# Another order of the work per image, another prelude, and all 32 images written out

**Trace summary.** The page is one execution under the profiler, slowest core; times in us unless marked ns, Lnnn a source line. Parts: engine busy times, 40 slices in busy tenths (PEclk is TensorE's granted clock), DMA queues, the critical chain, the costliest instruction groups (busy, mean ns, idle before and its releaser), DMA issues. The chain is left out here.

```text
span 547.5 us, 9220 instructions
## 1 busy us (share of the span) xinstructions
PE 522.0 (95%) x3171; PEld 308.2 (56%) x3171; DVE 525.3 (96%) x448; ACT 475.8 (87%) x483; POOL 154.5 (28%) x138
## 2 busy tenths in 40 slices
PE   1898999999999999999999999999999999999995
PEld 0454655556555555655555555555555555555553
DVE  4999999999999999999999999999999999999985
ACT  2879999999989999899999999899998999999841
POOL 2313332232333223233322233322223332222320
PEclk9998999999999999999999999999999999999999
DMA  7535999999999999999999999999999999998766
GB/s 277 235 119 157 294 282 276 272 267 280 362 260 313 306 286 281 367 269 304 295 306 286 295 335 251 343 304 271 287 354 279 297 321 275 273 305 222 194 191 258
DMA packets 27959, 152.61 MB, mean 279 GB/s; under 512 B 3488, under 2 KB 3488, under 8 KB 27936
## 3 DMA queue, kind: packets, MB, share of 16 engines
q1 hardware_dynamic: 18576, 102.77, 48.3%
q0 software_dynamic: 8784, 48.98, 45.8%
q10 hardware_dynamic: 576, 0.59, 0.3%
HBM read 100.94 MB, written 51.38 MB: 278 GB/s over the span
## 5 line engine op out<-in xcount | busy, mean ns | idle before, releaser
L841 PE MATMUL even_rows<-parts,w_lhsT 128*128 128x392 f16 (+1 forms) x1536 | 265.8, 329 | 4.3 <-DVE parts L679 1.9
L841 PE MATMUL odd_rows<-parts,w_lhsT 128*128 128x392 f16 (+1 forms) x1536 | 263.3, 327 | 1.9 <-ACT d_sb L430 1.7
L841 PEld LDWEIGHTS even_rows<-parts,w_lhsT 128*128 128x128 f16 x1536 | 150.0, 99 | 105.9 <-issue 6.9
L841 PEld LDWEIGHTS odd_rows<-parts,w_lhsT 128*128 128x128 f16 x1536 | 147.3, 97 | 110.4 <-issue 11.8
L672 DVE SCALAR_TENSOR_TENSOR parts<-plane,norm_scale,parts 128x1568 f16<-128x1568 f32 x111 | 203.5, 1843 | 1.6 <-ACT parts L439 1.5
L349 POOL TENSOR_TENSOR plane<-x 128x756 f32<-128x756 f32 x64 | 97.4, 1522 | 343.3 <-DVE plane L609 115.9
L439 ACT ACTIVATE parts<-plane,norm_scale 128x1568 f16<-128x1568 f32 x111 | 177.7, 1601 | 9.2 <-ACT plane L473 4.9
L478 ACT ACTIVATE junk<-x,negmean 128x3136 f16<-128x3136 f32 x32 | 92.7, 2898 | 0.0
L424 ACT ACTIVATE c_sb<-even_rows,bias_sb,out_scale 128x1568 f32<-128x1568 f32 x32 | 53.1, 1659 | 15.9 <-PE even_rows L841 15.9
L387 POOL DMA_DIRECT2D y<-in_x_dram x61 | 54.2, 988 | 31.2 <-DVE y L689 29.4
L689 DVE SCALAR_TENSOR_TENSOR y<-odd_rows,out_scale,c_sb 128x1568 f32<-128x1568 f32 x31 | 57.4, 1853 | 2.2 <-issue 1.3
(11 more groups left out here) (67 smaller groups left out, 132.9 us busy)
## 6 DMA issues: line engine op xcount, KB each, us to landing
x<-in_x_dram SPq DMA_DIRECT2D x64, 784.0 KB, 12.0
out_dram<-y SPq DMA_DIRECT2D x63, 784.0 KB, 6.2
y<-in_x_dram POOLq DMA_DIRECT2D x61, 784.0 KB, 12.1
out_dram<-y SPq DMA_DIRECT2D x2, 392.0 KB, 3.7
y<-in_L_conv_weight_dram ACTq DMA_DIRECT2D x1, 576.0 KB, 6.5
wp_sb<-in_L_conv_Wp_dram ACTq DMA_DIRECT2D x1, 0.5 KB, 7.6
wn_sb<-in_L_conv_Wn_dram ACTq DMA_DIRECT2D x1, 0.5 KB, 7.9
bias_sb<-in_L_conv_bias_dram ACTq DMA_DIRECT2D x1, 0.5 KB, 7.8
```

The source lines that it names most:

```text
L841: ins = nc.tensor.matmul(product_ps(odd, b, b + 1)[:, 0, r0 - b * BANK_ROWS:r1 - b * BANK_ROWS, :], w_lhsT[:, prod, kh, :], part(img, prod ...
```

**Timings so far.**

| what | value |
|---|---|
| time, median of 3 | 548.46 us (548.22 to 550.05) |
| profiled execution, its own time | 549.22 us |
| its span | 547.5 us |
| TensorE busy | 522.0 us (95%) |
| VectorE busy | 525.3 us (96%) |
| ScalarE busy | 475.8 us (87%) |
| GpSimd busy | 154.5 us (28%) |
| HBM read and written | 100.94 and 51.38 MB |
| instruction DMA (two queues) | 0.18 and 0.10 MB |

**Task.**

```python
# x: (32, 128, 56, 56) f32; weight: (128, 128, 3, 3); Wp, Wn: one scalar each
max_val = max(abs(weight)); delta = 0.05 * max_val        # _quantize, shortened
wq = where(weight > delta, Wp, where(weight < -delta, -Wn, 0))
v = groupnorm(x, G=32, eps=1e-5)                          # mean and variance over 4 channels x 56 x 56
out = x + conv3x3(v, wq, padding=1) + bias
```

**Change tried.** The loop of four slots goes: all slots are written out, for every engine. Within a slot the order of VectorE, ScalarE and TensorE is another: the squares of the next image (not of the one after it) are summed in a slot, VectorE makes plane C of the image two ahead (not three), and `sum_stats` stands between products D and A, behind a wait for the copy of C's result. In the first slot the mean of the second image comes from a small matmul of its own, the weights are turned in another order, and ScalarE copies the last two of them; the warm-up has seven matmuls. GpSimd's first half of plane B waits for plane A in every slot.

```diff
@@ -189,16 +190,8 @@
             q0 = p * N_IMG // X_BUFS
-            def edge_slot(k):
+            for k in range(-1, N_IMG + 1):
                 emit(*[Image(q0, k + d) if 0 <= k + d < N_IMG else None for d in range(-1, ahead)])
-
-            for k in range(-1, X_BUFS):
-                edge_slot(k)
-            with eng.Fori(q0, q0 + N_IMG // X_BUFS - 2) as q:
-                for j in range(X_BUFS, 2 * X_BUFS):
-                    emit(*[Image(q, j + d) for d in range(-1, ahead)])
-            for k in range(N_IMG - X_BUFS, N_IMG + 1):
-                edge_slot(k)
         w_max_ps = odd_ps[:, PSUM_BANK:PSUM_BANK + P]
...
-                def first_half_b(img, now, third):
+                def first_half_b(img, now):
                     pool.wait_ge(x_loaded[img.buf], img.turn * 32 + 32)
                     wait(pool, lo_ready[B], img.count())
                     if now:
                         wait(pool, product_done[A], now.half(1, 1, 1))
-                        if now.j == 0:
-                            pool.wait_ge(plane_ready[A], img.count(plus=1))
-                        elif third:
-                            pool.wait_ge(sum_ready, third.count(plus=1))
-                        else:
-                            pool.wait_ge(plane_ready[A], img.count(plus=1))
+                        pool.wait_ge(plane_ready[A], img.count(plus=1))
                     else:
-                        pool.wait_ge(std_ready, img.count(plus=1))
+                        pool.wait_ge(sum_ready, img.count(plus=1))
                     difference_b(img, 0)
...
@@ -415,6 +399,13 @@
             nc.scalar.activation(root_of_zero[:], no_bias[:], ACT.Sqrt)
             def run(p):
+                def copy_turned_weights(js):
+                    for j in js:
+                        wait(act, product_done[j], p * N_IMG * HALVES)
+                        act.wait_ge(w_turned, 4 * p + j + 1)
+                        nc.scalar.activation(w_lhsT[:, j].rearrange("p k c -> p (k c)"), turned_ps(j),
+                                             ACT.Copy).then_inc(last_w_ready, 1)
+
                 def copy_c(img):
...
@@ -490,43 +481,30 @@
                 def emit(prev, now, nxt, far):
                     first_slot, second_slot = not now and not prev, now and not prev
                     if first_slot:
-                        take_mean(nxt)
+                        take_mean(nxt, first=True)
                         sum_squares(nxt)
+                        edges(nxt)
+                        root(nxt)
                         centre(nxt)
-                        root(nxt)
-                        take_mean(far)
-                        edges(nxt)
                         make_first_hi(nxt)
+                        take_mean(far, first=True)
                         make_hi(nxt, D)
-                    elif second_slot:
-                        sum_squares(nxt)
-                        make_hi(now, A)
+                    elif now:
+                        if second_slot:
+                            copy_turned_weights((A, B))
+                            make_hi(now, A)
+                        if nxt:
+                            sum_squares(nxt)
+                        make_hi(now, B)
                         copy_c(now)
-                        make_hi(now, B)
-                        root(nxt)
-                        take_mean(far)
-                        copy_d(now)
-                        centre(nxt)
-                        make_hi(nxt, C)
-                        make_hi(nxt, D)
-                        sum_squares(far)
-                        edges(nxt)
-                        make_hi(nxt, A)
-                    elif now:
                         if nxt:
                             root(nxt)
                         if far:
                             take_mean(far)
+                        copy_d(now)
                         if nxt:
                             centre(nxt)
-                        make_hi(now, B)
-                        copy_c(now)
-                        if nxt:
                             make_hi(nxt, C)
-                        if far:
-                            sum_squares(far)
-                        copy_d(now)
-                        if nxt:
                             make_hi(nxt, D)
                             edges(nxt)
                             make_hi(nxt, A)
...
                         if p == 0:
@@ -726,61 +704,50 @@
                         make_first_c(nxt, 1)
                         if p == 0:
                             ternary_weights()
-                            output_scales()
+                        make_first_d(nxt, 0)
                         make_c(far)
-                        make_first_d(nxt, 0)
+                        rstd_of_x(nxt)
                         turned_weights((C, D))
-                        rstd_of_x(nxt)
                         make_first_d(nxt, 1)
                         make_first_lo(nxt)
-                    elif second_slot:
-                        make_a(now)
+                    elif now:
+                        if second_slot:
+                            make_a(now)
                         make_lo(now, D)
-                        turned_weights((A, B))
+                        if prev:
+                            output_rows(prev, ODD)
+                        if second_slot and p == 0:
+                            output_scales()
                         make_lo(now, A)
-                        make_c(far)
+                        if far:
+                            make_c(far)
+                        if second_slot:
+                            make_d(nxt)
                         make_lo(now, B)
-                        make_d(nxt)
-                        first_rstd(nxt)
-                        make_a(nxt)
-                        newton_factor(nxt)
-                        scale_of_x(nxt)
-                        output_rows(now, EVEN)
-                        make_lo(nxt, C)
-                        make_lo(nxt, D)
-                        make_c(third)
-                    elif now and nxt:
-                        output_rows(prev, ODD)
-                        first_rstd(nxt)
-                        make_lo(now, A)
-                        newton_factor(nxt)
-                        make_d(nxt)
-                        scale_of_x(nxt)
-                        make_lo(now, B)
-                        make_lo(nxt, C)
-                        make_a(nxt)
-                        if third:
-                            make_c(third)
-                        output_rows(now, EVEN)
-                        make_lo(nxt, D)
-                    elif now:
-                        output_rows(prev, ODD)
-                        make_lo(now, A)
-                        make_lo(now, B)
-                        if p == 0:
-                            add_half_residual(prev)
-                        for odd in (EVEN, ODD):
-                            add_last_residual(now, 0, odd)
-                        last_output_rows(now, 0, 2, EVEN, first_rows_done[EVEN])
-                        last_output_rows(now, 0, 2, ODD, first_rows_done[ODD])
-                        for odd in (EVEN, ODD):
-                            add_last_residual(now, 1, odd)
-                        last_output_rows(now, 2, 3, EVEN, last_rows_done[EVEN])
-                        last_output_rows(now, 2, 3, ODD, last_rows_done[ODD])
-                        last_output_rows(now, 3, 4, EVEN, even_done)
-                        last_output_rows(now, 3, 4, ODD, odd_done)
-
-                slots(p, dve, emit, ahead=4)
+                        if nxt:
...
+                slots(p, dve, emit)
...
-                def sum_stats(img, ahead, start=True):
+                def sum_second_mean(img):
+                    pe.wait_ge(sum_ready, img.count(plus=1))
+                    nc.tensor.matmul(mean_ps, group_mean[:], sum_of(img), start=False, stop=True,
+                                     skip_group_check=True).then_inc(mean_summed, 1)
+
+                def sum_stats(img, ahead, start=False):
                     pe.wait_ge(sumsq_ready, img.count(plus=1))
                     if ahead:
                         pe.wait_ge(sum_ready, ahead.count(plus=1))
-                        nc.tensor.matmul(stats_ps, group_mean[:], sums[:, img.buf, :], start=start, stop=True,
-                                         skip_group_check=not start).then_inc(var_summed, 1)
-                    else:
-                        nc.tensor.matmul(var_ps, group_mean[:], sums[:, img.buf, 0:1], start=True,
-                                         stop=True).then_inc(var_summed, 1)
+                    to = stats_ps if ahead else var_ps
+                    of = sums[:, img.buf, :] if ahead else sums[:, img.buf, 0:1]
+                    nc.tensor.matmul(to, group_mean[:], of, start=start, stop=True,
```

(80 more changed lines are left out.)

**Predicted.** VectorE was taken to set the steady pace (99.58 of 100 us busy, TensorE 99.52), the period staying near 16 us. Start 1.0 + 1.5, loop 1.3 and end 0.5 sum to 4.3 us: 548.46 to about 544.2 us, range 541.0 to 548.6.

**Effect.** The edit hardly moved the run time (-0.47%).

| | before | after |
|---|---|---|
| time, median of 15 runs each | 548.46 us | 545.80 us |
| ratio after to before (95% interval) | | 0.9953 (0.9943 to 0.9963) |
| profiled execution, its own time and span | 549.22, 547.5 us | 545.59, 543.8 us |
| TensorE, VectorE busy | 522.0, 525.3 us | 521.0, 525.8 us |
| ScalarE, GpSimd busy | 475.8, 154.5 us | 476.0, 151.3 us |

A forecast was written before the change was run, and what follows sets the result against it.

The forecast's parts named there:

- The start, 2.5 us: First images: 1.0 us for weight copies moved to ScalarE, 1.5 of 2.2 us of VectorE's gaps before low parts.
- the granted clock only between 44 and 52 us: Second image: TensorE's granted clock was 0.79; a smoother image may save part, but nothing was counted.
- The loop, 1.3 us: Loop boundary: VectorE's issue gap, six times, 1.3 us in all, goes; nothing charged for fetching more code.
- The period stays near 16 us: Steady stretch: VectorE sets the pace and its work for an image is unchanged, so the period stays near 16 us.
- The way to slower: Each image: C low part tied to ScalarE's C high part; with first-copy wait, 0.2 us in 30 images, near 550.2 us.
- A new wait of about 2 us for the copy of the first result: Image 0: perhaps 2 us for ScalarE's copy before the third product, set against the clock saving, so nothing counted.
- The end, 0.5 us: Last image: its D low part no longer stands before its first product; with TensorE bound there, 0.5 us gained.

**Why the prediction was right in direction and too large.**

The forecast was 544.2 us in a range of 541.0 to 548.6 us; measured were 545.8 us against 548.46 us. Faster was right, and the range held; the sum was made of the wrong terms.

The main cause of the measured gain is the new prelude and order of the first two images. TensorE reaches the third image at 54.55 us in place of 61.12 us, 6.57 us earlier, and it does so at 54.56 us too when the loop is kept. Its first product starts 1.38 us earlier (20.27 against 21.65 us); the statistics of the second image come at 30.35 us and not at 33.68 us, and TensorE no longer waits 0.98, 0.35 and 1.40 us for the second image's low part, a further image's sum and its mean. The half pace that followed these waits in the profile before was worth next to nothing: in the old order written out the second image ran at full pace there and took 19.75 us against 19.82 us, because TensorE then waited 1.46 us for ScalarE's copy of D's result. How the 6.57 us divide between prelude and order, no run separates. Of the gain 5.5 us are left at the last image and 3.7 us at the end of the profiled span; the medians differ by 2.7 us.

- *The start, 2.5 us: 1.0 for weight copies moved off VectorE, 1.5 for its gaps.* Right sign, far too small, and for the wrong reason. With the copies put back on VectorE the changed kernel took 545.66 us against 545.80 us: a cost doesn't show. The step that failed is to read the start from VectorE's gaps; the start hung on TensorE and ScalarE: from its first product to the third image TensorE of the new kernel shows one wait, 1.75 us for ScalarE's copy, and is busy otherwise. The first C product ran 6.30 us in place of 4.09 us, and the prediction, which looked at the granted clock only between 44 and 52 us, missed it. Still, that was the smaller part: with seven more warm-up matmuls, which brought that product to 4.09 us, the old kernel took 547.86 us, 0.8 us less by the ratio.
- *The loop, 1.3 us: VectorE's gap at the boundary goes, and written-out slots cost nothing.* This step failed. The old order written out took 550.15 us: each slot 16.07 us, against 15.93 us in the loop and 16.27 us at its boundary. The slots that were written out before show no gap of VectorE, as the prediction says, but they take 16.07 us as well (60.98 to 77.05 us), and that could be read beforehand. The new order with the loop kept took 549.93 us. Neither part alone makes the kernel faster; only together they do. A short gap on one engine was no measure of what the form of the code does to a chain across three engines.
- *The period stays near 16 us because VectorE sets it and its work is the same.* It stayed near 16 us, but VectorE alone doesn't set it. In the old order written out, a handoff from TensorE to ScalarE that was 0.14 us longer made each slot 0.14 us longer than inside the loop. In the new order a ring sets it: reciprocal, C low part, products C and D, statistics, deviation, and the reciprocal again, 16.05 us, with a wait of 0.13 us before the reciprocal. With the deviation read 0.15 us earlier that gap is gone, a slot takes 15.90 us and the kernel 541.70 us.
- *The way to slower, a tight chain from the scale factor over ScalarE's high part to the C low part, at 0.2 us an image.* The output pass covered this chain: VectorE has no gap before C's low part. A tight chain was there, but at another place, behind the statistics, and on the whole the 29 images cost 1.07 us, not 6.
- *A new wait of about 2 us for the copy of the first result.* It came, with 1.75 us.
- *The end, 0.5 us.* This step failed too. From the last image's C product to VectorE's last pass nothing was gained (17.42 us, before 17.40 us), and the last store lands 5.5 us after its issue in place of 3.6 us, queued behind the stores of the image before. With one of these let go early, without its x, the last store took 4.0 us. The end was lost in transfers, not in the last product.

**What to carry to other kernels.**

Where two engines are both 99% busy, look for the ring that joins them: follow one result from engine to engine around one period and add up; a read moved 0.15 us earlier in it, about 30 times over, was worth more (4.1 us) than the whole change. Writing a loop out is not free or good by itself: measure it with the order in which it will stand. A gain in the middle reaches the end only if the last transfers come earlier too.

**What the runs showed of the hardware.**

**A granted clock of 1.00 in the profile didn't mean full pace at the start.** In the kernel before, matmuls of the same shape took 509 ns by the median in the first C product and 328 ns in the kernel after; the granted clock of both stretches is given as 1.00. Just before the product of the kernel before, TensorE had rested for 1.94 us. With seven more warm-up matmuls, and without that rest, the product took 4.09 us and not 6.30 us. The Trainium skill (TensorE: Matmul & The Clock Gate, What's actually happening) says that the throttled state is the default and activity releases it; this agrees with the run, while the column of the profile doesn't show it.

**The same wait of TensorE sometimes costs the clock.** After the 1.75 us wait for the first copy, the changed kernel's first A product ran at full pace in its profile. In the run with the early store it followed the same wait and took from 30.26 to 35.87 us, 5.61 us in place of 3.93 us, with a granted clock of 0.79 in the window, a mean over its two levels, 2.4 and 1.2 GHz (in the profile with the copies on VectorE as well, in the other two with this order not; why is open):

```profile
28.00:36.00 8.00, 6.25 (x29) 3.17 (x28) 6.48 (x8) 6.98 (x9) 0.00 (x0) 0.79 0.41 167
```

**GpSimd and VectorE hold each other up in some pairs of instructions.** The comparison that makes the negative weights takes 0.88 us on VectorE in the kernel before. In the kernel after, GpSimd's first half of plane B runs at that time (10.67 to 12.14 us), and it takes 1.68 us. The low part at 24.68 us, beside GpSimd's second half (24.52 to 25.99 us), takes 2.96 us in place of 1.84 us, nearly as if it had begun when GpSimd was done. In the kernel before it is GpSimd that loses: begun 0.16 us after a low part, its half takes 3.02 us and not 1.47 us. Beside an output pass, which reads one input from PSUM, neither is longer (1.47 us at 34.97 us, beside 1.84 us at 34.78 us). The Trainium skill (SBUF — State Buffer, SBUF: two separate sides) says that the port pair which the two share is an exclusive lock and no split of bandwidth; the durations agree within 0.3 us.
